# Stores cut in three, with at most two in flight, in a pairwise-product kernel bound by its writes to memory

## The chip, the cores and the metric

The kernel runs on the 8 cores of one Trainium2 chip. Every core works on its own eighth of the batch, and no data pass between cores. The metric is the device time of the slowest core, in microseconds (us).

## The reference

The input is float32 of shape (2048, 32, 64): for each of 2048 samples a table of 32 fields d by 64 values. The reference multiplies, in each field, every value by every other, and lays the 64 x 64 x 32 products of a sample out anew as 32 groups of 64 x 64, of which it keeps the part above the diagonal, 2016 of 4096:

```python
xt = jnp.transpose(x, (0, 2, 1))
had = jnp.einsum('bhd,bmd->bhmd', xt, xt)
had = had.reshape(B, F, D, D)
iu, ju = jnp.triu_indices(D, k=1)
V = had[:, :, iu, ju]
return V.reshape(B, -1)
```

With h = 2f + a and m = 2j + b (a and b are 0 or 1), group f holds in row 32a + j and column 32b + d the product x[d, 2f + a] * x[d, 2j + b]. All of it is float32; the output is 2048 x 32 x 2016 values, 528 MB, of which each core writes 66 MB. A core reads 2.1 MB.

## The kernel before

Each core has 256 samples, in two tiles (t) of 128, one sample to a partition. The products of a group f fall into three parts: "square" (a = 0, b = 1: 32 x 32 = 1024 products), "triangle0" (a = b = 0) and "triangle1" (a = b = 1), 496 products each, those above the diagonal. (The code calls the groups fields, and the host puts the output in its final order.) A **unit** is one tile, one part and some groups: 8 groups for a square (8192 columns of float32, 4096 KB over the 128 partitions) and 16 for a triangle (7936 columns, 3968 KB). A tile has four square units, then two of triangle0 and two of triangle1; the two tiles make 16 units, numbered u = 0 to 15 in the order in which they are computed (the list `units`).

Only three queues carry work, and their order is written out by hand:

- **ScalarE's DMA queue** (lines 106 and 108) loads the input: the first tile in three DMAs of 256, 256 and 512 KB, the second in one of 1024 KB.
- **VectorE** (DVE, line 123, in `multiply`) computes unit after unit with `tensor_tensor` products, 4 instructions to a square, 10 to a triangle and a few more in unit 0. Unit u goes to buffer u % 5. From unit 5 on (line 132) VectorE first waits for the buffer's semaphore, so for every store of unit u - 5.
- **SyncE's DMA queue** (line 149) stores: for each piece it waits for VectorE's count `piece_computed` and issues one DMA from the buffer to the output. Unit 0 is stored in five pieces (two of 512 KB, three of 1024 KB), units 1 and 2 in two pieces of 2048 KB each, and each unit from 3 on whole, in one DMA: 22 stores in all. At the end (line 153) SyncE waits for the stores of all five buffers.

SyncE waits for nothing but the products before it issues a store, so as many stores may stand in the DMA queue as there are full buffers. Each store is spread over the core's 16 DMA engines, and each adds 16 to the semaphore of its buffer, `piece_stored[b]`. In each partition a whole unit is one contiguous run of 32 KB (31 KB for a triangle), on the chip and in memory.

Of the kernel before, what the change touches and what calls it, by code (L numbers as in the profile page):

```python
# [19 lines left out]
FIELDS = {"square": 8, "triangle0": 16, "triangle1": 16}  # L20
BAND = 8
BUFFERS = 5


FIRST_LOADS = ((0, 8), (8, 16), (16, 32))
# [2 lines left out]
FIRST_STORES = (  # L28
    ((0, 1, 2), (1, 2, 1), (2, 3, 1), (3, 4, 1)),
    ((0, 2, 1), (2, 4, 1)),  # L30
    ((0, 2, 1), (2, 4, 1)),
)


def steps_of(part, size):


    if part == "square":
        return [(j, 0, BAND, 1, 0, size) for j in range(0, size, BAND)]
    steps, side = [], size // 2  # L40
    while side:

        left = range(0, size, 2 * side)
        if len(left) < side:
            steps += [(at, at + side, side, 1, 0, side) for at in left]
        else:
            steps += [(row, side, len(left), 2 * side, 2 * side, side) for row in range(side)]
        side //= 2
    return steps


def starts_of(part, size):

    starts = [0]
    for _, _, count, _, _, columns in steps_of(part, size):
        starts.append(starts[-1] + FIELDS[part] * count * columns)
    return starts


def build(nc: bass.Bass, x_dram: bass.AP, out_drams: dict):  # L60
    batch, F, halves, D = x_dram.shape
    TILES = batch // P
    ROW = halves * D
    X = F * ROW

    assert F == D and FIRST_LOADS[-1][1] == F and FIRST_LOADS[0][1] >= FIELDS["square"]
    assert all(j0 % BAND == 0 for j0, _ in FIRST_LOADS)


    units = [(t, part, f) for t in range(TILES) for part in PARTS for f in range(0, F, FIELDS[part])]  # L70
    steps = {part: steps_of(part, D) for part in PARTS}
    starts = {part: starts_of(part, D) for part in PARTS}
    UNIT = max(starts[part][-1] for part in PARTS)

    def pieces_of(u):


        part = units[u][1]
        pieces = []
        for n0, n1, cuts in FIRST_STORES[u] if u < len(FIRST_STORES) else ((0, len(steps[part]), 1),):  # L80
            assert cuts == 1 or n1 == n0 + 1
            at, width = starts[part][n0], (starts[part][n1] - starts[part][n0]) // cuts
            fields = FIELDS[part] // cuts
            pieces += [(at + c * width, at + (c + 1) * width, range(n0, n1), c * fields, fields)
                       for c in range(cuts)]
        return pieces

    def stores_from(buffer, before):

        return sum(len(pieces_of(u)) for u in range(buffer, before, BUFFERS))  # L90

    with ExitStack() as ctx:  # L92
        x = ctx.enter_context(nc.sbuf_tensor("x", [P, TILES * X], F32))
        products = [ctx.enter_context(nc.sbuf_tensor(f"products{b}", [P, UNIT], F32)) for b in range(BUFFERS)]
        rows_loaded = [ctx.enter_context(nc.semaphore(f"rows_loaded{n}")) for n in range(len(FIRST_LOADS))]
        tile_loaded = [ctx.enter_context(nc.semaphore(f"tile_loaded{t}")) for t in range(1, TILES)]
        piece_computed = ctx.enter_context(nc.semaphore("piece_computed"))
        piece_stored = [ctx.enter_context(nc.semaphore(f"piece_stored{b}")) for b in range(BUFFERS)]
        block = ctx.enter_context(nc.Block())

        @block.scalar
        def _(act):

            x_rows = x_dram.rearrange("b j half d -> b (j half d)")
            for n, (j0, j1) in enumerate(FIRST_LOADS):
                act.dma_start(x[:, j0 * ROW:j1 * ROW], x_rows[0:P, j0 * ROW:j1 * ROW]).then_inc(rows_loaded[n], 16)  # L106
            for t in range(1, TILES):
                act.dma_start(x[:, t * X:(t + 1) * X], x_rows[t * P:(t + 1) * P]).then_inc(tile_loaded[t - 1], 16)

        @block.vector  # L110
        def _(dve):
            def multiply(u, n, skipped, fields):

                t, part, f = units[u]
                a, b = PARTS[part]
                j, d, count, dj, dd, columns = steps[part][n]
                in0 = bass.AP(x, t * X + (f + skipped) * ROW + a * D + d,
                              [[TILES * X, P], [ROW, fields], [dd, count], [1, columns]])
                in1 = bass.AP(x, t * X + j * ROW + b * D + d,
                              [[TILES * X, P], [0, fields], [dj * ROW + dd, count], [1, columns]])  # L120
                out = bass.AP(products[u % BUFFERS], starts[part][n] + skipped * count * columns,
                              [[UNIT, P], [count * columns, fields], [columns, count], [1, columns]])
                return nc.vector.tensor_tensor(out, in0, in1, MULT)  # L123

            load_from = {j0: n for n, (j0, _) in enumerate(FIRST_LOADS)}
            for u, (t, part, _) in enumerate(units):
                if t > 0 and units[u - 1][0] < t:

                    dve.wait_ge(tile_loaded[t - 1], 16)
                if u >= BUFFERS:  # L130

                    dve.wait_ge(piece_stored[u % BUFFERS], 16 * stores_from(u % BUFFERS, u))
                for _, _, piece_steps, skipped, fields in pieces_of(u):
                    for n in piece_steps:
                        if u == 0 and skipped == 0 and steps[part][n][0] in load_from:

                            dve.wait_ge(rows_loaded[load_from[steps[part][n][0]]], 16)
                        last = multiply(u, n, skipped, fields)
                    last.then_inc(piece_computed, 1)

        @block.sync
        def _(sp):
            computed = 0
            for u, (t, part, f) in enumerate(units):
                for c0, c1, _, _, _ in pieces_of(u):
                    computed += 1

                    sp.wait_ge(piece_computed, computed)
                    sp.dma_start(out_drams[part][t, f // FIELDS[part]][:, c0:c1],
                                 products[u % BUFFERS][:, c0:c1]).then_inc(piece_stored[u % BUFFERS], 16)  # L150
            for b in range(BUFFERS):

                sp.wait_ge(piece_stored[b], 16 * stores_from(b, len(units)))


def pairs_and_columns(part, size):
# [43 lines left out]
```

## Time and profile before

| What | Value |
|---|---|
| Time, median of 3 runs | 201.16 us (200.65 to 201.34) |
| The profiled execution: span of its slowest core, core 5 | 200.4 us |
| Spans of its eight cores | 198.2 to 200.4 us |
| VectorE busy | 144.2 us (72%), 113 products |
| Data moved by the core | 68.17 MB, mean 340 GB/s over the span |

For the profiled execution the profile gives its spans only, from the first instruction to the last; its slowest core's span of 200.4 us lies 0.8 us below the median of the runs. In the profile's strips the span is cut in 40 slices of 5 us, and each digit is a busy share in tenths. The DMA figure is the mean over the core's 16 DMA engines. A DMA "lands" when its last engine has raised the semaphore. Where the windows view shows a DMA share slightly above 1, packets that reach over the end of a window are counted in it.

### The profile page before, as it was taken

How to read it: one execution, taken by the hardware profiler on the slowest of the kernel's cores; microseconds unless marked ns; L12 is line 12 of the kernel's file. 1: busy time of each engine (PE TensorE's matmuls, PEld its weight loads, DVE VectorE, ACT ScalarE, POOL GpSimd, SP SyncE). 2: the span in 40 equal slices, each digit the busy share in tenths (PEclk: the TensorE clock that was granted, in tenths of full speed). 3: DMA queues.
4: the chain of work that ended last, by engine and by line, in shares of the span. 5: the costliest groups of instructions: out<-in, count | busy, mean ns of one | idle time of the engine just before them, and what ended most of it. 6: DMA issues, size and time to landing. Idle time of an engine off the chain costs nothing.

```text
span 200.4 us, 170 instructions; the slowest of 8 cores (198.2 to 200.4 us)
## 1 busy us (share of the span) xinstructions
DVE 144.2 (72%) x113; POOL 0.2 (0%) x4
## 2 busy tenths in 40 slices
DVE  1999999999999999999999999998592000000000
POOL 0000000000000000000000000000000000000000
DMA  5999999999999999999999999999999999999993
GB/s 140 242 416 348 368 347 353 343 373 373 334 335 368 336 368 342 368 336 355 355 340 379 334 340 366 360 340 353 353 340 376 330 374 342 355 355 342 368 336 127
DMA packets 3745, 68.17 MB, mean 340 GB/s; under 512 B 416, under 2 KB 416, under 8 KB 1056
## 3 DMA queue, kind: packets, MB, share of 16 engines
q1 hardware_dynamic: 3168, 66.06, 93.8%
q10 hardware_dynamic: 576, 2.10, 4.1%
q14 instruction: 1, 0.01, 0.0%
HBM read 2.10 MB, written 66.06 MB: 340 GB/s over the span
## 4 chain that ended last, share of the span: by engine, by line
DVE 52%; DMA 22%; DVEq 1%; ACTq 0%; issue 0%
DVE products L123 52%; DMA square_dram<-products 20%; DMA x<-x_dram 3%; DVEq L92 1%; ACTq L106 0%
## 5 line engine op out<-in xcount | busy, mean ns | idle before, releaser
L123 DVE TENSOR_TENSOR products<-x 128x256 f32<-128x256 f32 (+2 forms) x113 | 144.2, 1357 | 7.5 <-DMA x<-x_dram 4.5
L180 POOL MEMSET const-bfloat16-1.0<- 128x1 bf16 x1 | 0.1, 101 | 0.0
L180 POOL MEMSET const-uint8-127<- 128x1 uint8 x1 | 0.1, 101 | 0.0
L180 POOL MEMSET const-float32-1.0<- 128x1 f32 x1 | 0.1, 100 | 0.0
L180 POOL MEMSET const-float32-0.0<- 128x1 f32 x1 | 0.1, 99 | 0.2 <-issue 0.2
## 6 DMA issues: line engine op xcount, KB each, us to landing
triangle_dram<-products SPq DMA_DIRECT2D x8, 3968.0 KB, 37.4
square_dram<-products SPq DMA_DIRECT2D x5, 4096.0 KB, 36.1
square_dram<-products SPq DMA_DIRECT2D x4, 2048.0 KB, 14.5
square_dram<-products SPq DMA_DIRECT2D x3, 1024.0 KB, 9.8
x<-x_dram ACTq DMA_DIRECT2D x1, 1024.0 KB, 10.9
square_dram<-products SPq DMA_DIRECT2D x2, 512.0 KB, 8.0
x<-x_dram ACTq DMA_DIRECT2D x2, 256.0 KB, 4.6
x<-x_dram ACTq DMA_DIRECT2D x1, 512.0 KB, 7.4
```

Source lines behind the costliest of these rows:

```text
L92: with ExitStack() as ctx:
L123: return nc.vector.tensor_tensor(out, in0, in1, MULT)
L180: nc = bacc.Bacc("TRN2", target_bir_lowering=False, num_devices=CORES)
```

## The change

Units 0, 1 and 2 keep their pieces. Each later unit is stored in three DMAs of nearly equal size: 2752, 2752 and 2688 columns of a square (1376, 1376 and 1344 KB), 2688, 2624 and 2624 columns of a triangle. With 13 such units there are 9 + 39 = 48 stores in place of 22. SyncE waits for the products once per piece or unit, and from the third store on it also waits, before it issues store n, until store n - 2 has landed. There are two semaphores, one for the even stores and one for the odd. VectorE's wait for a free buffer is now on both, for the counts that stand for every store up to the last one of unit u - 5. The computation is not touched.

```diff
+THIRDS = {"square": (0, 2752, 5504, 8192), "triangle0": (0, 2688, 5312, 7936), "triangle1": (0, 2688, 5312, 7936)}
+IN_FLIGHT = 2
...
-    def stores_from(buffer, before):
-
-        return sum(len(pieces_of(u)) for u in range(buffer, before, BUFFERS))
+    def stores_of(u):
+
+        if u < len(FIRST_STORES):
+            return [(c0, c1, 1) for c0, c1, _, _, _ in pieces_of(u)]
+        cuts = THIRDS[units[u][1]]
+        return [(c0, c1, n == 0) for n, (c0, c1) in enumerate(zip(cuts, cuts[1:]))]
+
+    def stored(slot, stores):
+
+        return 16 * len(range(slot, stores, IN_FLIGHT))
+
+    stores_before = [0]
+    for u in range(len(units)):
+        stores_before.append(stores_before[-1] + len(stores_of(u)))
...
-                    dve.wait_ge(piece_stored[u % BUFFERS], 16 * stores_from(u % BUFFERS, u))
+                    for slot in range(IN_FLIGHT):
+                        dve.wait_ge(slot_stored[slot], stored(slot, stores_before[u - BUFFERS + 1]))
...
-            computed = 0
+            computed = stores = 0
             for u, (t, part, f) in enumerate(units):
-                for c0, c1, _, _, _ in pieces_of(u):
-                    computed += 1
-
-                    sp.wait_ge(piece_computed, computed)
+                for c0, c1, newly_computed in stores_of(u):
+                    if newly_computed:
+                        computed += 1
+
+                        sp.wait_ge(piece_computed, computed)
+                    slot = stores % IN_FLIGHT
+                    if stores >= IN_FLIGHT:
+
+                        sp.wait_ge(slot_stored[slot], stored(slot, stores))
                     sp.dma_start(out_drams[part][t, f // FIELDS[part]][:, c0:c1],
-                                 products[u % BUFFERS][:, c0:c1]).then_inc(piece_stored[u % BUFFERS], 16)
-            for b in range(BUFFERS):
-
-                sp.wait_ge(piece_stored[b], 16 * stores_from(b, len(units)))
+                                 products[u % BUFFERS][:, c0:c1]).then_inc(slot_stored[slot], 16)
+                    stores += 1
+            for slot in range(IN_FLIGHT):
+
+                sp.wait_ge(slot_stored[slot], stored(slot, stores))
```

## Rows read from the trace of the kernel before

**Rows 1.** The page: span, busy time, the DMA strip and the bytes.

```profile
span 200.4 us, 170 instructions; the slowest of 8 cores (198.2 to 200.4 us)
...
DVE 144.2 (72%) x113; POOL 0.2 (0%) x4
...
DMA  5999999999999999999999999999999999999993
...
HBM read 2.10 MB, written 66.06 MB: 340 GB/s over the span
```

**Rows 2.** Who waited for whom, on SyncE's queue (total us, times, longest).

```profile
SPq L149 <- DVE products L123: 143.7, 22, 11.6
```

**Rows 3.** Windows of core 5, late: stretch, its length, busy us, PEclk, DMA share, GB/s.

```profile
15.00:30.00 15.00, 15.00 (x8) 0.00 (x0) 1.00 1.02 356
170.00:190.00 20.00, 0.00 (x0) 0.00 (x0) 1.00 1.00 351
190.00:195.00 5.00, 0.00 (x0) 0.00 (x0) 1.00 0.99 336
195.00:200.00 5.00, 0.00 (x0) 0.00 (x0) 1.00 0.40 152
```

**Rows 4.** Two whole squares, units 9 and 10: issue (timeline), us to landing (DMA view).

```profile
94.34 0.33 SPq L149 DMA_DIRECT2D square_dram<-products  x1
...
square_dram<-products SPq DMA_DIRECT2D x1, 4096.0 KB, 36.1
...
103.15 0.33 SPq L149 DMA_DIRECT2D square_dram<-products  x1
...
square_dram<-products SPq DMA_DIRECT2D x1, 4096.0 KB, 39.3
```

**Rows 5.** Windows of core 5, the start, in the columns of rows 3.

```profile
0.00:5.00 5.00, 0.76 (x1) 0.20 (x4) 1.00 0.58 141
5.00:10.00 5.00, 4.69 (x4) 0.00 (x0) 1.00 0.95 242
10.00:11.00 1.00, 1.00 (x1) 0.00 (x0) 1.00 0.91 377
11.00:12.00 1.00, 1.00 (x2) 0.00 (x0) 1.00 1.04 426
12.00:13.00 1.00, 1.00 (x1) 0.00 (x0) 1.00 1.04 430
13.00:14.00 1.00, 1.00 (x2) 0.00 (x0) 1.00 1.10 451
1.00:2.00 1.00, 0.00 (x0) 0.00 (x0) 1.00 0.13 29
```

**Rows 6.** The first three stores: issue (timeline), and us to landing (DMA view).

```profile
5.49 0.38 SPq L149 DMA_DIRECT2D square_dram<-products  x1
...
square_dram<-products SPq DMA_DIRECT2D x1, 512.0 KB, 7.7
...
6.62 0.34 SPq L149 DMA_DIRECT2D square_dram<-products  x1
...
square_dram<-products SPq DMA_DIRECT2D x1, 512.0 KB, 8.4
...
9.23 0.33 SPq L149 DMA_DIRECT2D square_dram<-products  x1
...
square_dram<-products SPq DMA_DIRECT2D x1, 1024.0 KB, 8.8
```

**Rows 7.** The loads: their issues (timeline), and times to landing (by tile).

```profile
0.73 1.33 ACTq L106 DMA_DIRECT2D x<-x_dram  x3
...
DMA to landing us min/median/max: 3.5/6.6/10.9
```

**Rows 8.** The last store, a triangle: issue (timeline), us to landing (DMA view).

```profile
151.72 0.33 SPq L149 DMA_DIRECT2D triangle_dram<-products  x1
...
triangle_dram<-products SPq DMA_DIRECT2D x1, 3968.0 KB, 48.2
```

More of the change, by code:

```diff
@@ L97, in build @@
         piece_computed = ctx.enter_context(nc.semaphore("piece_computed"))
-        piece_stored = [ctx.enter_context(nc.semaphore(f"piece_stored{b}")) for b in range(BUFFERS)]
+        slot_stored = [ctx.enter_context(nc.semaphore(f"slot_stored{s}")) for s in range(IN_FLIGHT)]
         block = ctx.enter_context(nc.Block())
```

## The prediction

> **What bounds the kernel now.** I read the page first, for which engine is full. VectorE is busy 72% of the span, and nearly all of that ends by 152 us; the DMA strip stands at 9 in every slice but the first and the last, and 66 MB are written [rows 1]. So the DMA engines are full and the compute engine has finished some 48 us before the end. Then I read who waits: SyncE's queue waits 22 times, once for each store, and every time for products [rows 2], so before the change nothing but the products holds a store back, and stores queue up behind one another. The third view is the windows [rows 3]: the core moves 351 GB/s with its DMA engines fully busy, and 356 in the stretch in which the stores are of 1024 and 2048 KB. That is no ceiling of the engines themselves: at 11 to 14 us, with loads in the mix, they moved 426 to 451 [rows 5]. Something shared slows them later (the memory behind them is my reading; no row names it), so an engine that pauses may leave its share to another. Last, the depth of the queue: the store of unit 9 landed at 94.34 + 36.1 = 130.4 us, that of unit 10 at 103.15 + 39.3 = 142.5 [rows 4], 12.0 us apart, so about three whole stores were outstanding. The time is the start, then 66 MB at 350 GB/s, then an uneven end: the sum must look for moments at which a DMA engine has nothing queued.
>
> **The change part by part.**
>
> *SyncE issues 26 more DMAs.* One issue occupies its queue for 0.33 us [rows 4], 8.6 us in all, on a queue that waits 143.7 us [rows 2]. Cost 0. What hides it is the store already in flight, and that cover is counted below.
>
> *Each store adds 16 semaphore writes to the DMA engines.* The trace has no price for them alone. The stretch with small stores is not slower than the one with 4096 KB stores (356 against 351 GB/s [rows 3]); if 1.4% of a 4 us store were hidden in that difference, it would be 0.06 us, times 26 = 1.5 us. Nothing excludes that a cut is free, and nothing suggests a gain. I take 0.1, near the rows' equality; bounds 0 and 1.5.
>
> *VectorE waits on two semaphores for the same event*, the landing of all of unit u - 5, eleven times (units 5 to 15). It has 48 us in hand after its last product (its last store is issued at 151.72 [rows 8]). Cost 0; if stores were so late that this went, the DMA engines would have idled far longer already.
>
> *The start.* Store 3 (1024 KB) was issued at 9.23 us. Now it must wait for store 1, issued at 5.49 and landed 7.7 later, at 13.2 [rows 6]. What is queued until then? Loads 2.10 MB and stores 1 and 2, 1.05 MB: 3.15 MB. The windows of rows 5 moved 5 x 141 + 5 x 242 + 377 + 426 + 430 KB per us, 3.15 MB, by 13.0 us. So the engines run dry at 13.0 on average. New data begin about 1 us after an issue: the first load was issued at 0.73 [rows 7] and the window from 1 to 2 us already moves 29 GB/s at a share of 0.13 [rows 5]. That makes 14.2, a gap of 1.2 us, in which 430 to 451 GB/s flowed before [rows 5]. The gap isn't the same for all engines: store 2 landed at 6.62 + 8.4 = 15.0 [rows 6], so its slowest engine had work until some 14.3, and it waits hardly at all. If only the slowest engine counts, the cost is 0; if the volume counts, 1.2. The far bound takes the whole 3.5 us of a 256 KB load [rows 7] less its own 0.6 us at 424 GB/s as the delay of new data, 2.9 instead of 1: 3.1 us. I take 0.7. The next stores are safe: store 4 may be issued at 15.0, while store 3 has data until 14.2 + 2.5 at the least; stores 5 and 6 have 0.8 us in hand or more by the same count.
>
> *The steady part: 39 thirds, two at a time.* A third has on average 66.06 MB less the first three units' 12.58, over 39: 1.37 MB, 3.9 us at 351 GB/s. A slot's lap (landed, issue, data, landed) may last two thirds' time, 7.8 us, before an engine starves. The lap needs 0.1 us to wake and issue, at most 2.9 us of fixed delay (above), and its own data, 3.2 us at 424 GB/s or 3.9 at 351: 6.2 to 6.9 us. So 0.9 to 1.6 us are in hand. Cost 0; the cover is the other store in flight, and without it every third would pay its 3 us. Engines that are ahead of the slowest by more than this margin are held back to it, once, and what they leave free goes to the others. I allow -0.6 (a steadier shared stream) to +1.5 for that coupling.
>
> By the Trainium skill (DMA: Bandwidth & Descriptors, "Anatomy of one DMA") a DMA has a fixed cost of about 2.0 us beside bytes / 436e3, mostly the receipt of the last write; by that figure 26 more stores would add 52 us if the cost lay bare and nothing if the other store covers it, and as an estimate the lap would be 2.0 + 3.2 = 5.2 us.
>
> *The end.* From 190 us on the core moved 5 x 336 + 5 x 152 KB, 2.44 MB [rows 3]; at 351 GB/s that is done by 197.0. The last store landed at 151.72 + 48.2 = 199.9 [rows 8]. Some 0.5 us may be the last landing itself; about 2.4 us come from engines that finish unevenly, after drifting apart over the run. Two stores in flight hold them within about a third. Gain between 0 and 2.4; I take 0.3, since the lag allowed is still most of what they show now.
>
> **Sum:** 0.1 + 0.7 + 0 - 0.3 = +0.5. The profiled execution's span of 200.4 becomes 200.9; with the 0.76 by which the median of the runs lies above it, 201.7. The measurement can tell about 0.3%, 0.6 us, from no change.
>
> **The rivals.**
>
> *Turnaround too long (slower).* The place is each third's gap: SyncE waits for a landing, and a fast DMA engine is empty before the new data come. For it: the shared path is loaded by all cores here, while my fixed delay of 2.9 us comes from the first load. Against it: that load's figure is itself a high one. Since engines can catch up at 424 GB/s, it decides once the fixed delay passes 7.8 - 0.1 - 3.2 = 4.5 us; at 5 us each pair of thirds loses 0.5, times 19.5, 10 us: 211. If engines can't catch up, it decides from 3.8 us on; a shortfall of 0.1 to 0.2 per pair, seen by the engines that lead only, gives 2 to 4 us: 203 to 205. The Trainium skill (HBM Reference, "Latency") has an access at 0.2 us on average and 2 us at high load, which would push towards this rival. Chance 0.2, most of it near 204.
>
> *Alignment pays (faster).* The same rows as for the end: if the shallow queue keeps the engines so close that 1.5 of the 2.4 us return, and the start costs 0.3, the sum is -1.1: 200.1. For it: the slowest engine never starves at the start. Against it: a bounded lead still leaves a lag of over 1 us. Chance 0.2.
>
> *The limit binds nowhere that matters.* The landing rate is set by the shared path alone, the slowest engine never waits, nothing is regained: 201.2. Chance 0.15. (That the limit doesn't act at all is out: about three stores of 4 MB stand queued now.)
>
> **How the numbers follow.** The forecast, 201.7, has 0.45; its own range is 200.8 to 202.8. Below 200.56 is faster: 0.17 of the alignment rival and 0.02 of the forecast. Within 0.3%, 200.56 to 201.76: 0.15, 0.03 and 0.23 of the forecast. Above: 0.2 of the turnaround rival and 0.2 of the forecast. So 0.19, 0.41 and 0.40. The range of 200.0 to 204.4 leaves out a tenth on either side.
>
> **What would show it.** Step by step in the new profile: a dip of the DMA share and rate at 13 to 15 us, about 0.5 MB deep; the third store issued near 13.3; from 30 to 190 us still 350 to 354 GB/s and a share near 1.0; thirds landing 3.9 us apart, with 6 to 8 us from issue to landing; VectorE still done by 155 us; a last window that empties faster than 0.40 of 5 us. A steady rate under 345 would be the turnaround rival; a rate above 356, or an end before 199 us with an unchanged rate, would refute my sum on the other side, and so would a start without a dip.

## The result, and the profile after

The changed kernel takes 202.00 us (median of 20 runs, 201.21 to 202.99) against 201.26 us before (20 runs, 200.65 to 202.19): a ratio of 1.0039, 95% interval 1.0025 to 1.0052. It is 0.7 us slower.

The page of the changed kernel, to be read beside [rows 1]:

```profile
span 200.2 us, 225 instructions; the slowest of 8 cores (197.2 to 200.2 us)
...
DVE 144.1 (72%) x113; POOL 0.2 (0%) x4
...
DMA  6989999999999999999999999999999999999994
GB/s 151 230 352 390 360 350 363 350 334 352 350 348 346 358 356 346 361 348 361 350 357 354 344 351 348 339 354 346 352 344 357 351 351 354 340 363 354 348 355 203
...
triangle_dram<-products SPq DMA_DIRECT2D x16, 1312.0 KB, 7.7
square_dram<-products SPq DMA_DIRECT2D x10, 1376.0 KB, 8.0
```

The strip is full again but for one 8 in the third slice (10 to 15 us). A third lands 7.7 to 8.2 us after its issue (medians), where a whole unit took up to 49.6 before: the queue is shallow. Who waits, on SyncE's queue of the same kernel, against the single row of [rows 2]:

```profile
SPq L168 <- DMA triangle_dram<-products: 52.4, 15, 3.8
SPq L167 <- DMA square_dram<-products: 49.7, 13, 5.9
SPq L168 <- DMA square_dram<-products: 42.9, 11, 5.5
SPq L167 <- DMA triangle_dram<-products: 24.4, 7, 3.7
SPq L168 <- DVE products L136: 6.3, 4, 4.9
```

46 waits are for a landing now and 4 for products. The windows of its slowest core, core 4, in the columns of [rows 3] and [rows 5], and the issue of the third store:

```profile
12.00:13.00 1.00, 1.00 (x1) 0.00 (x0) 1.00 0.92 377
13.00:14.00 1.00, 1.00 (x2) 0.00 (x0) 1.00 0.38 156
14.00:15.00 1.00, 1.00 (x1) 0.00 (x0) 1.00 0.99 418
...
15.00:30.00 15.00, 15.00 (x8) 0.00 (x0) 1.00 1.02 367
30.00:190.00 160.00, 118.49 (x101) 0.00 (x0) 1.00 1.01 351
170.00:190.00 20.00, 0.00 (x0) 0.00 (x0) 1.00 1.00 351
190.00:195.00 5.00, 0.00 (x0) 0.00 (x0) 1.00 1.00 356
195.00:200.00 5.00, 0.00 (x0) 0.00 (x0) 1.00 0.52 214
```

```profile
13.07 0.33 SPq L168 DMA_DIRECT2D square_dram<-products  x1
```

The third store goes out at 13.07 us and not at 9.23 [rows 6], and between 13 and 14 us the DMA engines are busy 0.38 of the time, where it was 1.10 at 451 GB/s [rows 5]. Taken over all eight cores, the same view has 420 GB/s before and 329 after from 10 to 15 us, so 0.45 MB less, 1.3 us at 351 GB/s. From 15 to 30 us it has 356 before and 371 after: 0.23 MB, half of it, is made good, nearly all of it by 20 us (396 GB/s against 352). From 30 to 190 us it is 352.6 in both kernels. In the mean of the cores the steady part neither lost nor won.

Something else is in the view of the cores of the changed kernel (cores 0 and 1 are a pair, 2 and 3, and so on):

```profile
core 0: 199.9 us, clock 1.000
core 1: 197.6 us, clock 1.000
core 2: 197.9 us, clock 1.000
core 3: 199.5 us, clock 1.000
core 4: 200.2 us, clock 1.000
core 5: 197.2 us, clock 1.000
core 6: 197.7 us, clock 1.000
core 7: 199.4 us, clock 1.000
```

In every pair one core ends 1.6 to 3.0 us before the other. In the profiled execution of before no two of a pair were over 1.8 us apart. The metric is the slowest core, so the unevenness counts.

The two grow apart in the steady part. The same stretch of cores 0 and 1, first in the changed kernel, then in the kernel before:

```profile
30.00:190.00 160.00, 119.21 (x101) 0.00 (x0) 1.00 1.01 351
30.00:190.00 160.00, 118.08 (x101) 0.00 (x0) 1.00 1.01 355
...
30.00:190.00 160.00, 118.81 (x101) 0.00 (x0) 1.00 1.01 352
30.00:190.00 160.00, 118.34 (x101) 0.00 (x0) 1.00 1.01 353
```

Over all four pairs, the cores that end later move 351.0 GB/s from 30 to 190 us and those that end earlier 354.3; before it was 352.3 and 353.0. For the later cores that is 1.3 GB/s less than before, 0.6 us over the 160 us.

### The profile page after: what moved, and what is told of

Its sections match the earlier page's. It is cut to its first block, busy times and chain, and to the rows that moved or that the text cites. A ratio compares the mean times of both kernels' runs of the same rounds, so it can differ in the third digit from the quotient of the medians.

```text
span 200.2 us, 225 instructions; the slowest of 8 cores (197.2 to 200.2 us)
## 1 busy us (share of the span) xinstructions
DVE 144.1 (72%) x113; POOL 0.2 (0%) x4
## 4 chain that ended last, share of the span: by engine, by line
DMA 64%; DVE 11%; DVEq 1%; issue 0%; SPq 0%
DMA square_dram<-products 39%; DMA triangle_dram<-products 23%; DVE products L136 11%; DMA x<-x_dram 2%; DVEq L105 1%; SPq L167 0%
## 5 line engine op out<-in xcount | busy, mean ns | idle before, releaser
L136 DVE TENSOR_TENSOR products<-x 128x256 f32<-128x256 f32 (+2 forms) x113 | 144.1, 1358 | 7.7 <-DMA x<-x_dram 4.4
```

## The experiments

Twelve kernels ran, in three groups of four; those of a group ran on one chip beside the kernel before. Since tenths of a percent matter, the table has beside the ratio three figures worked out from the spans of all cores in the runs of a kernel (12 runs each, 2 of e4; 29, 35 and 34 of before on the three chips): the mean span of the eight cores less that of before on the same chip, the span of the slowest core less that of before, and the mean difference within a pair. The first is known to 0.07 to 0.16 us (95%), the second to 0.2 to 0.4, the third to 0.2 to 0.35. Before, the difference within a pair was 1.28, 1.41 and 1.13 us in the three groups.

| Kernel | Median us (before) | Ratio, 95% interval | Mean span less before | Slowest span less before | In a pair |
|---|---|---|---|---|---|
| e1 start free, then as the change | 201.26 (201.22) | 0.9999 [0.9985, 1.0013] | -0.33 | -0.23 | 1.86 |
| e2 thirds, no limit | 201.44 (201.22) | 1.0007 [0.9992, 1.0022] | +0.17 | +0.04 | 1.30 |
| e3 whole units, two in flight | 201.49 (201.22) | 1.0013 [0.9993, 1.0033] | +0.40 | +0.27 | 1.20 |
| e4 thirds, one in flight | 243.69 (201.22) | 1.211 [1.2073, 1.2147] | +40.1 | +42.1 | 0.20 |
| e5 limit at the start only, whole units | 202.67 (202.55) | 1.0002 [0.9979, 1.0024] | +0.33 | +0.09 | 1.36 |
| e6 limit at the start only, thirds | 203.03 (202.55) | 1.0006 [0.9985, 1.0027] | +0.07 | +0.34 | 2.22 |
| e7 the change | 203.09 (202.55) | 1.0022 [1.0002, 1.0041] | +0.06 | +0.40 | 2.39 |
| e8 the change, three in flight | 202.49 (202.55) | 0.9989 [0.9969, 1.0010] | -0.17 | -0.27 | 1.88 |
| e9 limit and thirds in the last four units | 200.46 (200.91) | 0.9984 [0.9965, 1.0003] | -0.25 | -0.39 | 1.20 |
| e10 thirds in the last four units, no limit | 201.07 (200.91) | 1.0009 [0.9992, 1.0026] | -0.04 | +0.08 | 1.31 |
| e11 as e1 | 201.10 (200.91) | 1.0012 [0.9998, 1.0027] | -0.20 | 0.00 | 1.86 |
| e12 the change | 201.76 (200.91) | 1.0043 [1.0025, 1.0061] | +0.32 | +0.72 | 2.31 |

**e1, the start freed.** The edit gives the first FREE stores a semaphore each and no limit. The experiments e2 to e6, e9 and e10 are built on it.

```diff
+FREE = 9
...
+    def landed(store):
+
+        if store < FREE:
+            return free_stored[store], 16
+        return slot_stored[store % IN_FLIGHT], 16 * len(range(store % IN_FLIGHT, store + 1, IN_FLIGHT)) \
+            - 16 * len(range(store % IN_FLIGHT, FREE, IN_FLIGHT))
...
-                    for slot in range(IN_FLIGHT):
-                        dve.wait_ge(slot_stored[slot], stored(slot, stores_before[u - BUFFERS + 1]))
+                    for store in range(stores_before[u - BUFFERS], stores_before[u - BUFFERS + 1]):
+                        dve.wait_ge(*landed(store))
...
-                    if stores >= IN_FLIGHT:
+                    if stores >= IN_FLIGHT and stores >= FREE:
...
-                        sp.wait_ge(slot_stored[slot], stored(slot, stores))
+                        sp.wait_ge(*landed(stores - IN_FLIGHT))
```

> The first nine stores (units 0 to 2) are issued without a limit, each with a semaphore of its own; from unit 3 on thirds, two in flight, as in the change. If the start's gap is the cost (theory A): the third store goes out near 9.2 us again, 13 to 14 us moves over 420 GB/s, and the time falls by about 1 us against the change, to a ratio of 0.996 to 1.000 against before. If the two cores of a pair drifting apart is the cost (theory B: in the change's profiled run the spans of each pair differ by 1.6 to 3.0 us, their mean being below that of before), and it comes from the limit in the steady part, the start changes little: ratio 1.002 to 1.005, spans of a pair still 1.5 to 3 us apart.

The windows of its slowest core, core 0:

```profile
12.00:13.00 1.00, 1.00 (x1) 0.00 (x0) 1.00 1.08 418
13.00:14.00 1.00, 1.00 (x2) 0.00 (x0) 1.00 1.12 446
...
15.00:30.00 15.00, 15.00 (x8) 0.00 (x0) 1.00 1.01 353
30.00:190.00 160.00, 118.38 (x101) 0.00 (x0) 1.00 1.01 351
```

The gap is gone, and with it 0.7 us of the change's time, though the two were not timed side by side (e11 and e12 were). This is theory A's result. But theory B saw something too: the pairs stay uneven (1.86 us) with the start freed, while the mean span is 0.33 us below before.

**e2, the thirds without a limit:** FREE = 48.

> The stores of the change, 48 of them, thirds from unit 3 on, but none waits for another: each has its own semaphore. If 26 more DMAs cost anything by themselves (16 semaphore writes each), it shows here: the prediction's term is 0.1 us, bounds 0 and 1.5, so a ratio of 1.000 to 1.001, at most 1.0075. Theory B expects the spans of a pair as close as before (0.2 to 1.8 us).

1.0007, with an interval down to 0.9992 and up to 1.0022: 26 more DMAs cost at most 0.4 us, and perhaps nothing. The pairs are as even as before, so thirds alone don't pull them apart.

**e3, whole units with two in flight:**

```diff
-THIRDS = {"square": (0, 2752, 5504, 8192), "triangle0": (0, 2688, 5312, 7936), "triangle1": (0, 2688, 5312, 7936)}
+THIRDS = {'square': (0, 8192), 'triangle0': (0, 7936), 'triangle1': (0, 7936)}
...
+FREE = 0
```

> Whole units (22 stores as before), but at most two stores in flight from the third store on. The start's gap is as in the change; in the steady part a slot's lap may last 24 us, so nothing can starve and the DMA engines may drift apart by up to a whole store. Theory A: the same loss as the change or more, ratio 1.003 to 1.006. Theory B, if the shallow limit in bytes makes the pair uneven: spans of a pair nearer than in the change (under 1.5 us) and a ratio of 1.000 to 1.003.

Its gap is deep too (131 and 49 GB/s from 13 to 15 us on its slowest core). The ratio lies where theory B put it, and the pairs are even, but the mean span rose by 0.40 us. So the gap costs all cores something, and with whole units in flight it makes no pair more uneven than before.

**e4, one in flight:** IN_FLIGHT = 1 and FREE = 9.

> Thirds one at a time from unit 3 on, the first nine stores free. It lays bare the fixed delay of a lap: each third then takes its own data (3.2 us at 424 GB/s, less if more is to be had) plus the fixed delay and 0.1. With the 2.9 us of the prediction a lap is 6.2 us and the time about 201 + 39 x (6.2 - 3.9) = 291 us; with a delay of 1.5 to 2 us it is 4.8 to 5.3 and the time 236 to 256 us; the rival of a long turnaround would need over 4.5 us, 7.8 a lap and over 350 us.

The slowest core in the windows view, and its stores in the DMA view:

```profile
30.00:190.00 160.00, 118.62 (x101) 0.00 (x0) 1.00 0.68 280
```

```profile
triangle_dram<-products SPq DMA_DIRECT2D x16, 1312.0 KB, 4.9
square_dram<-products SPq DMA_DIRECT2D x10, 1376.0 KB, 5.1
```

1.37 MB at 280 GB/s is a lap of 4.9 us; 0.68 of it, 3.3 us, moves data, and 1.6 us are the fixed delay laid bare (wake and issue included). The time says the same: (243.69 - 201.22) / 39 = 1.09 us more for each third, a lap of 5.0. With two in flight a lap may take 7.8 us, so 2.8 are in hand. The turnaround rival is out.

**e5, e6, e7 and e8** ask whether the gap alone is the cost, and whether depth is the cure. e5 has whole units (FREE = 22, the cuts of e3), e6 thirds (FREE = 48), and in both

```diff
-                    if stores >= IN_FLIGHT and stores >= FREE:
+                    if IN_FLIGHT <= stores < 9:
```

> The kernel before with one thing added: stores 3 to 9 each wait until the store two before them has landed; whole units follow without a limit. If the gap at the start is the whole cost of the change (theory A), it is here too: ratio 1.003 to 1.005. The run of whole units with two in flight gave 1.0013 with a gap at 13 to 15 us as deep as the change's; if that was no accident, the gap costs only 0.2 to 0.4 us by itself (the volume lost is caught up above 360 GB/s until 30 us), ratio 1.001 to 1.002, and the rest of the change's cost comes from gap and thirds together (theory C: a gap that leaves one core of a pair ahead, which the shallow queue then keeps or widens).

> The limit on stores 3 to 9 and the thirds, but the thirds without a limit. Theory A: ratio 1.003 to 1.005, as the change. Theory C: 1.001 to 1.002, with spans of a pair 1.3 us apart in the mean as before, and not 2.1 as in the change.

e7 is the change itself; e8 is the change with IN_FLIGHT = 3.

> The changed kernel itself beside the others on one chip: 1.0025 to 1.0052, spans of a pair some 2.1 us apart in the mean of the runs.

> The change with three stores in flight in place of two. The third store needs no wait, and the fourth goes out at 13.2 us, while the third still has data to move: no gap at 13 to 15 us. Theory A: ratio 0.997 to 1.001. Theory C: the same, with spans of a pair 1.3 to 1.8 us apart. If the steady limit as such costs, it stays above 1.002.

e7 itself came out at 1.0022, just under what was expected, with its pairs 2.39 us apart. Theory A in its plain form, that the gap costs 0.7 us wherever it stands, was missed: in e5 the median is 0.12 us above before and the interval reaches to 1.0024 only, although two of its cores moved only 256 and 262 GB/s from 10 to 15 us. Its mean span, +0.33, is like that of e3. Theory C's ratios, 1.001 to 1.002, lie within the intervals of e5 and e6, but its other half failed: the thirds of e6 run without a limit and the pairs are uneven all the same (2.22). By its median e6 stands 0.48 us above before, close to the change's 0.54, and its slowest core 0.34, while its ratio, 1.0006, does not show it; this chip's runs of before spread from 201.38 to 203.93, which is too much for the question. e8 has no gap (on its slowest core 422 and 418 GB/s from 12 to 14 us) and is not slower than before: a limit of three stores costs nothing that can be measured. Its pairs are uneven too (1.88), yet its slowest core ends no later than before, so an uneven pair need not cost time.

**e9 and e10, the limit at the end only.** Whole units up to unit 11, then thirds; FREE = 18 in e9 (two in flight for the last twelve stores), FREE = 30 in e10 (no limit).

```diff
+LATE = 12
...
-        if u < len(FIRST_STORES):
+        if u < LATE:
```

> Whole units without a limit until unit 11, thirds with two in flight for the last four units only (12 to 15). Theory D: what the limit brings is that the DMA engines of a core end together (with the start freed, the mean span of the cores was 0.33 us below before), and what it costs is the gap at the start and the pair that it makes uneven over the run. Then the last 48 us are enough for the gain and too short for the drift: mean span 0.2 to 0.4 us below before, cores of a pair 1.3 us apart, ratio 0.997 to 0.9995. If the limit doesn't align the engines, 1.000.

> The same thirds of the last four units without the limit, so that the cut and the limit are told apart. Theory D: as before, 1.000 to 1.001, mean span not below before. If the cut alone aligns the engines, it is as fast as the run with the limit.

The cores of e9:

```profile
core 0: 197.1 us, clock 1.000
core 1: 198.6 us, clock 1.000
core 2: 198.1 us, clock 1.000
core 3: 197.4 us, clock 1.000
core 4: 198.1 us, clock 1.000
core 5: 196.7 us, clock 1.000
core 6: 197.2 us, clock 1.000
core 7: 198.4 us, clock 1.000
```

Both figures of theory D came: the mean span is 0.25 us below before, the pairs are as even as before, and the median is 0.45 us below. The interval, 0.9965 to 1.0003, just holds 1: faster than the change by 1.3 us, and no more than probably faster than before. The cut without the limit, e10, has none of the gain; set against e10, e9's mean span is 0.21 us lower (give or take 0.08) and its time 0.46 (0.30), which is clear of noise.

**e11 and e12** put the freed start and the change on one chip.

> The first nine stores free, then the change, now on the same chip as the change itself: 0.6 to 0.8 us below it if the gap at the start acts as it did in the comparison across chips (ratio 0.999 to 1.001 against before); 0.1 to 0.4 us below it if the gap costs in the change what it costs alone.

> The changed kernel beside them: 1.002 to 1.005 against before; cores of a pair over 2 us apart in the mean of the runs.

0.66 us apart in the medians, 0.63 (give or take 0.27) in the mean time, 0.51 in the mean span. e11's ratio, 1.0012, lies a little above what was expected. What the gap costs in the change is confirmed.

**Which core of a pair ends last** can be read from the traces. In the six profiled executions in which the third store waits (the change, e3, e5, e6, e7 and e12) it is issued between 11.5 and 14.3 us, and in all 24 pairs the core that issues it later also ends later; in the changed kernel, for instance, core 0 issues it at 13.41 us and ends at 199.9, core 1 at 12.56 and 197.6. It is so without the gap too: before, the first store landed at 13.4 and 11.6 us on cores 0 and 1, 12.7 and 12.0 on 2 and 3, 11.8 and 13.2 on 4 and 5 and again on 6 and 7, and in each pair the core with the later landing ended later. So the order within a pair is settled before the limit acts and is not the change's doing; the change alters how far the two grow apart. Why one core of a pair is ahead at 12 us, the traces do not tell, since each core's times count from its own first instruction.

## Why the prediction was right, and where a term was off

The forecast was +0.5 us and 201.7 us; measured were +0.7 and 202.0, within its own range of 200.8 to 202.8 and on the side on which the sum leaned, though just over the 0.3% at which it called a time slower. The agreement is in part luck. By e11 and e12 the gap costs +0.6 us and all the rest +0.2; by e1 the rest is -0.1. The sum had +0.7 and -0.2, and three of its readings, named below, were not what happened.

- **More issues and more semaphore writes, 0.1 us (bounds 0 and 1.5).** e2's ratio of 1.0007 is 0.14 us, with an interval up to 0.4. The term holds within what can be measured.
- **VectorE's waits, 0.** It is busy 144.1 us as before; 0 holds.
- **The start, 0.7 us (0 to 3.1).** The events came as written: third store at 13.07 on the slowest core (predicted 13.2; 11.85 to 13.41 over the eight), engines dry around 13 us, data again at 14. In the change it costs 0.66 us (e12 less e11, side by side) to 0.74 (the change less e1, not side by side). The lost volume, 1.3 us, is twice that. The prediction came to its half by another road: it took 0.7 between 0 and 1.2 because some engines would hardly wait. What the windows show is that half of the volume was regained by 30 us, which its sum did not have, so the size is right by luck. With whole units the gap costs the mean core 0.3 to 0.4 us and the slowest 0.1 to 0.3 (e5, e3). Whether it truly costs more with thirds stays open: the interval of e5 is wide enough to hold 0.5 us.
- **The steady part, 0.** 352.6 GB/s before and after in the mean of the cores. It does not hold for the cores that end last, 351.0 instead of 352.3, and they are the ones that are timed. With the start freed the pairs split in the same way (351.3 and 354.0 in e1, 351.5 and 354.8 in e11), with free thirds much less (352.0 and 353.3 in e2). The fixed delay was taken as 2.9 us at most, from a load [rows 7]; e4 shows 1.6, so the margin was larger than claimed. The Trainium skill (DMA: Bandwidth & Descriptors, "Anatomy of one DMA") has about 2.0 us for a DMA issued by GpSimd; the prediction carried that over to these stores, which SyncE issues, and estimated a lap of 5.2. e4's 4.9 to 5.0 agrees within 0.3 us, and its fixed part is 1.6. With one in flight the cost was bare and ran to 42 us, with two it was covered.
- **The end, -0.3 us.** The gain is there, and not where the metric takes it: with the start freed the mean core ends 0.33 and 0.20 us sooner (e1, e11), and e9 keeps 0.25. The windows show it too: from 180 us to the end of its span a core's DMA engines are idle for 3.1 us in the mean of the eight cores before, 2.0 in the change, 2.3 in e9 and 2.6 in e10. But the slowest core's span gains only 0.23 us in e1 and nothing in e11, and the time nothing in either. Part of this is the pairs, which drift apart (1.86 us instead of 1.1 to 1.3): the slowest core stands 0.1 to 0.2 us further above the mean. Another 0.15 us is time beyond the slowest core's span, which no row explains. The pairs are the step that the prediction did not have: it treated the cores alike, and asked of the engines of one core only whether they end together. Its sign for the last window failed for the same reason: the share from 195 to 200 us was to fall below 0.40 and was 0.52 on the slowest core, which had 2.85 MB left at 190 us where before it was 2.44.
- **From span to time.** The prediction put the median 0.76 us above the span, by one profiled span of 200.4. In the runs since, the time lies 1.8 us above the slowest core's span before and 1.9 in the change, in the mean (202.03 and 200.2 in the profiled execution of the change). The profiled execution of before was therefore probably one of its longer ones, near 202.2. But for 0.1 us the error cancels, since the sum was made as a difference.

What is shown: the gap costs in the change, by its removal beside it on one chip (e12 and e11); the mean steady rate is untouched, and the later core of each pair gets less of it; the limit at the end gains, by its being placed alone (e9 against e10). What is only argued: that the memory path is shared by the pair and that the early finish of one core wastes its share. That the gap costs more with thirds than with whole units is not shown. Why small stores behind a gap or under a limit pull a pair apart was not settled; e6 says that the limit isn't needed for it, e1 that the gap isn't, e2 that thirds alone are not enough.

## What to carry to other kernels

Count what is queued for the DMA engines in bytes: here two stores of 1.37 MB in flight, 3.9 us of data each against a fixed delay of 1.6, kept the mean rate, and two of 512 KB at 5 to 13 us left a gap. In this case the limit did best where an even end pays, and not at the start. On a kernel bound by writes look at the spans of all cores, in pairs: as in e1, a limit can speed up the mean core and leave the slowest where it was.

## What the runs showed of the hardware that was not expected

- After the pause the stores ran above the rate of before: 396 GB/s from 15 to 20 us instead of 352, in the mean of the cores, and 371 instead of 356 from 15 to 30. So this gap cost about half of the volume that it lost. Whether this is catching up, or the fast stretch that had 420 GB/s from 10 to 15 us before and was moved back, no run tells.
- With thirds, and with either the gap or the limit, one core of a pair ends 1.9 to 2.4 us before the other, in the mean of 12 runs; with whole units, or thirds alone, 1.1 to 1.4. With one store in flight (2 runs) the two cores are 0.2 us apart in the mean, though the pairs of one run end up to 9 us apart.
